# Reordering a DMA queue in two stages of a gated attention and mixture-of-experts kernel

**Trace summary.** The page is one execution under the profiler, slowest core; times in us unless marked ns, Lnnn a source line. Parts: engine busy times, 40 slices in busy tenths (PEclk is TensorE's granted clock), DMA queues, the critical chain, the costliest instruction groups (busy, mean ns, idle before and its releaser), DMA issues. The chain is left out here.

```text
span 2746.0 us, 54132 instructions
## 1 busy us (share of the span) xinstructions
PE 2364.2 (86%) x19150; PEld 1773.7 (65%) x19150; DVE 1684.4 (61%) x2774; ACT 1324.9 (48%) x1516; POOL 758.8 (28%) x714
## 2 busy tenths in 40 slices
PE   3499999759999999999999899995889579888897
PEld 2366656446666666666666566663677479888897
DVE  4477787647566665566666566662333157777775
ACT  2233333257555655655655555650343156666564
POOL 0122222122111211111211211200223336666665
PEclk8699999879999999999999999998777589999998
DMA  4333333356655655555555556651201257777674
GB/s 109 128 131 146 131 133 138 123 146 156 154 127 123 145 141 136 141 116 137 147 143 129 131 123 148 150 119 44 66 31 37 72 173 207 216 212 204 192 204 134
DMA packets 388367, 373.62 MB, mean 136 GB/s; under 512 B 87965, under 2 KB 352413, under 8 KB 388125
## 3 DMA queue, kind: packets, MB, share of 16 engines
q1 hardware_dynamic: 373850, 353.95, 45.5%
q0 software_dynamic: 14304, 16.87, 3.1%
HBM read 221.23 MB, written 83.40 MB: 111 GB/s over the span
## 5 line engine op out<-in xcount | busy, mean ns | idle before, releaser
L982 DVE SCALAR_TENSOR_TENSOR att_prob<-att_ps_g,att_prob 128x512 f32<-128x512 f32 x512 | 329.5, 685 | 244.5 <-PE att_ps_g L1100 243.7
L894 ACT ACTIVATE att_prob<-att_ps_s 128x1024 f32<-128x1024 f32 x256 | 259.0, 1024 | 451.8 <-PE att_ps_s L1080 450.0
L437 DVE TENSOR_REDUCE prj_top<-prj_ps_s 128x2 f32<-128x1024 f32 x256 | 295.9, 1216 | 103.4 <-PE prj_ps_s L555 103.4
L851 POOL TENSOR_TENSOR att_dist<-att_cm,centre 128x256 f32<-128x256 f32 x128 | 76.8, 620 | 1008.3 <-DVE att_turn L969 972.7
L1100 PEld LDWEIGHTS att_ps_g<-att_wide,att_raw 64*128 64x128 f32 x4096 | 280.5, 195 | 15.6
L1114 PE MATMUL att_ps_v<-att_prob,att_v 128*64 128x256 f32 x2048 | 287.4, 403 | 1.1 <-DVE att_acc L991 0.7
L1100 PE MATMUL att_ps_g<-att_wide,att_raw 64*128 64x128 f32 x4096 | 281.1, 279 | 0.0
L1080 PE MATMUL att_ps_s<-att_q,att_k 64*128 64x256 f32 x2048 | 265.3, 378 | 0.0
L1668 POOL TENSOR_TENSOR ex_w_lo<-ex_w,ex_w_hi 128x2048 fp32r<-128x2048 f32 x39 | 180.5, 4628 | 136.2 <-ACT ex_w_hi L1704 136.2
L1698 ACT ACTIVATE ex_hid<-ex_ps_h,ex_b 128x256 f32<-128x256 f32 x312 | 148.4, 476 | 137.2 <-PE ex_ps_h L1766 124.9
L1080 PEld LDWEIGHTS att_ps_s<-att_q,att_k 64*128 64x128 f32 x2048 | 197.0, 189 | 24.9
(11 more groups left out here) (255 smaller groups left out, 5013.9 us busy)
## 6 DMA issues: line engine op xcount, KB each, us to landing
ex_w<-in_w SPq DMA_DIRECT2D x78, 1024.0 KB, 6.1
att_raw<-att_feat SPq DMA_DIRECT2D x512, 128.0 KB, 3.4
att_k<-k_rows SPq DMA_DIRECT2D x64, 512.0 KB, 5.8
att_v<-v_rows SPq DMA_DIRECT2D x64, 512.0 KB, 4.3
q_rows<-prj_q_full SPq DMA_DIRECT2D x32, 512.0 KB, 2.7
k_rows<-prj_k_full SPq DMA_DIRECT2D x32, 512.0 KB, 3.5
v_rows<-prj_v_full SPq DMA_DIRECT2D x32, 512.0 KB, 4.4
att_q<-q_rows SPq DMA_DIRECT2D x16, 1024.0 KB
```

The source lines that it names most:

```text
L437: nc.vector.tensor_reduce(top[:, t, 2 * s.j:2 * s.j + 2], ps_s[t % 2][:], op=ALU.max, axis=AX).then_inc(max_done, 1)
L894: nc.scalar.activation(out, ps_s[q % 2][:].rearrange("p e (a s) -> p e a s", a=2), ACT.Exp).then_inc(exp_done, 1)
L982: nc.vector.scalar_tensor_tensor(out=p, in0=ps_g[:, e, :].rearrange("p (h n) -> p h n", h=H), scalar=GEO_MIN, in1=p, op0=ALU.max, op1=ALU. ...
```

**Old kernel.**

| what | before |
|---|---|
| median of 3 runs | 2744.52 us (2734.84 to 2747.87) |
| the profiled execution | 2747.7 us, span 2746.0 us |
| PE busy | 2364.2 us (86%) |
| DVE busy | 1684.4 us (61%) |
| ACT busy | 1324.9 us (48%) |
| POOL busy | 758.8 us (28%) |
| mean granted TensorE clock | 0.925 |

**Computes.**

```python
# 8 sequences of 512 rows, 16 heads of 64; EMB 256, HID 1024, 8 experts, top 2
emb = box_relational_embedding(boxes)          # sin and cos of 4 features: the geometry of each pair
g = relu(einsum('bnmd,hd->bhnm', emb, Wg) + bg[None, :, None, None])
a = einsum('bhqd,bhkd->bhqk', q, k) / sqrt(64)
mn = softmax(log(clip(g, 1e-06, None)) + a, axis=-1)
out = einsum('bhqk,bhkd->bqhd', mn, v).reshape(b, nq, H * D_V) @ Wo.T + bo
...
for e in range(E):
    we = sum(where(k_index_f == e, k_prob_f, 0.0), axis=-1)
    h = silu(xf @ w1[e] + b1[e]) @ w2[e] + b2[e]
    out = out + we[:, None] * h
```

**Modification.** In each unit of attention the eight DMAs of `relabel` are issued ahead of those of `load_centres` and `load_queries`. In the experts the load of `tail` is taken out of `load_second` and issued after the next tile's `load_first`. `every_tile` calls front(n+1) and then back(n), so the queue's order goes from first(n+1), second(n), tail(n) to first(n+1), tail(n), second(n). The wait of `tail` for the additions of the tile two before moves with it.

```diff
                 if second.exists():
                     load_keys(second)
+                if nxt.exists():
+                    relabel(nxt)
                 if fourth.exists():
                     load_centres(fourth)
                 if u.w == 0 and u.plus(4).exists():
                     load_queries(u.plus(4))
-                if nxt.exists():
-                    relabel(nxt)
...
+            def prev(self):
+                return Tile(self.n - 1, 1 - self.i, self.before - 1)
...
                 sp.dma_start(b2_sb[t.i][:], b2[bass.ds(e, 1)].rearrange("o d -> (o d)").partition_broadcast(P)).then_inc(b2_in[t.i], 16)
+
+            def load_tail(t):
+
                 row = sp.value_load(tile_row[0:1, bass.ds(t.n, 1)], min_val=0, max_val=SPARE)
                 after(added[t.i], t.use * (16 * TB))
                 sp.dma_start(tail[t.i][:], xs_dram[bass.ds(row, SLOT_TILE), D:ROW].rearrange("(t p) d -> p t d", p=P)
                              ).then_inc(tail_in[t.i], 16)
 
-            every_tile(sp, load_first, load_second)
+            def front(t):
+
+                load_first(t)
+                if not (isinstance(t.n, int) and t.n == 0):
+                    load_tail(t.prev())
+
+            def back(t):
+                load_second(t)
+                if t.last:
+                    load_tail(t)
+
+            every_tile(sp, front, back)
```

**Effect.** Run time went up by 6.2%.

| | before | after |
|---|---|---|
| median | 2744.52 us (2734.84 to 2747.87) | 2915.47 us (2908.26 to 2919.92) |
| ratio, 95% interval | 1 | 1.0625 (1.0582 to 1.0668) |
| profiled execution: its time, span | 2747.7 us, 2746.0 us | 2919.92 us, 2917.8 us |
| first transposition of the experts | at 2203.2 us | at 2148.9 us |
| from there to the end of the span | 542.8 us | 768.9 us |

What follows compares the result with a forecast made beforehand. The prediction took the experts to be bound by a loop around a single tile, 21.7 us against 13.31. It summed 2744.5 - 55 for attention + 302 for the experts to near 2990 us, range 2910 to 3060.

Steps and rivals of the forecast that it cites:

- Attention gains about 55 us: Attention: with relabel's DMAs ahead of centres and queries, most of TensorE's 48.2 us wait goes and slower matmuls recover; 55 us off.
- a loop around one tile: Experts: additions of n-1 land, then tail, second weights, cast and split of n+1, then additions of n; 21.7 us against 13.31.
- 21.7 us a tile: Experts: the loop's terms summed, against 13.31 us a tile before, so 8.4 us more per tile.
- 1.2 us to the second weights: Experts, SyncE's queue: from the tail's load to the second weights' load, about 1.2 us.
- 5.5 their landing: Experts: second weights from issue to cast, 6.7 us before, taken as 5.5 with no first weights just ahead.
- the cast 1.92: Experts, ScalarE: casting a tile's second weights takes 1.92 us of the loop.
- the split 4.61: Experts, GpSimd: splitting a tile's second weights takes 4.61 us of the loop.
- The gap between split and additions: Experts, GpSimd: the gap after the split, ahead of the additions, taken as 1.45 us.
- from the first addition to the next tail: Experts: from the first addition at 2545.82 to the next tail load at 2552.86, 7.04 us.
- Some 36 tiles, so 302 us: Experts: 8.4 us more for each of some 36 tiles, 302 us lost in all.
- Products and first weights have time to spare inside the loop: Experts: products and first weights fit with time to spare inside 21.7 us a tile, even at a lower clock.
- The way to a gain: Experts: second weights load early enough, tiles stay at 13.31 us, only attention's gain remains, 2690 us; faster by over 0.5%: 0.05.

**Why the prediction was right in its direction and too high in its size.**

The main cause: the change put the wait for the additions of two tiles ago in front of the load of the second weights. With attention's half alone the kernel took 2692.2 us. With that wait moved as well, and the small DMA of `tail` left in its old place, it took 2886.6 us, so the wait alone costs 194 us; with the DMA moved and the wait taken away it took 2640.1; with both, as in the change, 2915.5. That is 5 us above the lower end of the predicted range of 2910 to 3060.

- *Attention gains about 55 us, because the relabelled features no longer stand behind centres and queries.* The mechanism was right: TensorE's wait for these features fell from 48.2 to 2.1 us between 600 and 1800 us, and its granted clock there rose from 0.97 to 0.99. With this half alone the kernel took 2692.2 us against 2737.9 beside it, so 46 us (40 to 58 by the interval); in the profile of the change the experts start 54 us earlier. Some of it was given back, as 8.0 us of TensorE waiting for the spread reciprocals behind the same queue.

- *The wait ahead of the second weights closes a loop around one tile: additions land, tail, second weights, cast, split, next additions.* This held, link by link, in the trace of after: issue at 2529.28, cast from 2534.69, split from 2536.67, additions from 2541.38, next tail at 2547.50; these links add up to the whole 19.41 us of the tile. That the loop closes through GpSimd's order rests on this trace first, as the two runs that opened it changed more than that. With the split taken off GpSimd and put on VectorE, where it is 2.3 us shorter, additions went out ahead of it and the kernel took 2750.6 us: 165 us less than the change, of which the shorter split can account for some 83. With the additions merely put ahead of the split on GpSimd it took 2928.5 us, no gain: the trace shows that the additions no longer waited for the cast, but that split, second product (7.1 to 8.6 us), VectorE and additions then made a loop of their own. The late second weights have another path that the prediction had not seen: TensorE waits for ScalarE's activations behind the late cast, 163.7 us in 31 waits from 2250 to 2850 us in the change. It did not set the time there, as the links above fill the tile without it.

- *21.7 us a tile.* It was 19.41. The terms up to the split were right: 1.2 us to the second weights (1.19), 5.5 their landing (5.41), the cast 1.92 (1.90), the split 4.61 (4.55). Two terms were mis-sized, because they were read where two other things ran beside them. The gap between split and additions was 1.45 us before and is 0.16 now. Before, VectorE's multiplication by the routing weights ran into the split: it took 3.27 us for two instructions, until 0.42 us after the split ended, and the additions need its result; now it is done long before the split starts, in 0.62 us. The lines are shown below. The Trainium skill, SBUF — State Buffer, section Who interferes with whom, states that VectorE's copies, casts and tensor_scalar operations in a two-port mode and a GpSimd operation shut each other out for a whole instruction. The trace agrees, by 3.27 us beside the split and 0.62 without it. The other term runs from the first addition to the next tail, 7.04 us before and 6.12 now (2541.38 to 2547.50). Before, first weights of one tile and second weights of another were on their way at that time; a mean of 207 GB/s moved from tail to tail, and 142 now. Of the 0.92 us, 0.48 are in GpSimd's two additions themselves (from the start of the first to the end of the second 4.21 us before, 2545.82 to 2550.03, and 3.73 now) and 0.44 in the time from there to the next tail. That the traffic is what they are due to was not tried by itself.

The multiplication before, and then after the change:

```profile
2541.52 3.27 DVE L1739 TENSOR_SCALAR ex_yt<-ex_yt,ex_tail 128x256 f32<-128x256 f32 x2
```

```profile
2529.24 0.62 DVE L1756 TENSOR_SCALAR ex_yt<-ex_yt,ex_tail 128x256 f32<-128x256 f32 x2
```

- *Some 36 tiles, so 302 us.* With 2.2 us a tile less the same sum gives 6.1 x 36 = 220 us, and the two halves measured apart give 2915.5 - 2692.2 = 223. The step that failed is thus the size of two terms of the loop, 1.29 and 0.92 us, times 36 tiles: 80 us, which is about the distance from 2990 to 2915; attention's gain, 9 us smaller than forecast by the medians, works the other way, but lies within its interval.

- *Products and first weights have time to spare inside the loop, even at a lower clock.* So it was. TensorE's mean granted clock over a tile was 0.82 in place of 1.00 (0.85 over 600 us of the experts), after it stood idle for more of the tile, and its busy time from tail to tail rose from 11.55 to 13.67 us, still well inside 19.41. No link of the loop is on TensorE, so the lower clock did not set the time here.

- *The way to a gain: the second weights come early enough for the split not to wait, and 2690 us remain.* The number is that of attention's half alone, 2692.2 us, but the condition did not hold: 31 of 31 splits in 600 us of the experts waited for the cast, 11.0 us each.

**What to carry to other kernels.**

A wait in an in-order queue belongs to everything behind it: before moving a load, follow its wait, and ask whether what now stands behind it is needed, through any engine's own order, to satisfy that same wait one step later. Such a loop costs its whole length at each step, whatever the engines' shares say; here the wait of a transfer of two numbers per row, moved ahead of a megabyte of weights, cost 194 us by itself and 223 us with the transfer. Giving the small load a slot of its own for each tile, so that it waits for nothing, was worth more than either order: 2640.1 us.

When the terms of such a loop are summed from a trace, look at what ran beside each of them; a gap or a landing read in a crowded stretch may be shorter where the loop itself empties the chip.

**What the runs showed of the hardware that was not expected.**

Beside GpSimd's split a cast of VectorE takes several times as long as without it. In the change's trace one of them took 3.68 us, from 2538.09 to 2541.77, as the split ran from 2536.67 to 2541.22; the next took 0.74 us. In the listing by line, for the same cast of 128x1024 (count, busy us, mean ns), in the change and then with the split on VectorE, where GpSimd has none:

```profile
L1739 DVE CAST ex_hid_hi<-ex_hid 128x1024 fp32r<-128x1024 f32 x78 | 163.5, 2097 | 299.5 <-ACT ex_hid L1715 299.4
```

```profile
L1735 DVE CAST ex_hid_hi<-ex_hid 128x1024 fp32r<-128x1024 f32 x78 | 55.2, 708 | 51.8 <-ACT ex_hid L1711 51.7
```

With the additions put ahead of the split on GpSimd one such cast took 5.76 us, from 2515.76 to 2521.52, about the whole of the split beside it (2515.88 to 2520.96). Even a copy of 4 numbers per partition took 3.2 to 3.3 us in the kernel that gave the tail a slot for each tile, again until the split's end. When such an operation stands on the path to the additions, as the multiplication of the kernel before did (3.27 us for 0.62), they start only after the split has ended.
